# A gated linear scan inside a Perceiver kernel: blocks of 32 steps in place of 16

**Profiler page.** One profiled execution on the slowest core, in us unless ns is written; L12 is line 12 of the kernel. 1 busy time (PEld: TensorE's weight loads), 2 busy tenths in 40 slices (PEclk: granted clock), 3 DMA queues, 4 the chain that ended last, 5 costly groups with the idle time before them and its releaser, 6 DMA issues.

```text
span 2170.5 us, 40801 instructions
## 1 busy us (share of the span) xinstructions
PE 1955.3 (90%) x14060; PEld 1281.3 (59%) x14124; DVE 1469.7 (68%) x2021; ACT 1284.2 (59%) x2099; POOL 1030.1 (47%) x966
## 2 busy tenths in 40 slices
PE   6899999899997508899999999999999999987888
PEld 2654544554454404666677666686666776665866
DVE  4577774588876995577777777757677677764513
ACT  2477775377774801667767667656677676763311
POOL 3356564255660000267657657555675665662000
PEclk9999999999998557999999999999999999998659
DMA  8632326644312810000000000200000000002000
GB/s 291 176 63 48 62 94 204 174 102 91 86 27 98 279 66 14 34 1 8 7 7 7 7 0 7 85 8 1 8 7 7 7 7 0 7 0 96 1 0 10
DMA packets 63567, 119.39 MB, mean 55 GB/s; under 512 B 7901, under 2 KB 48112, under 8 KB 57712
## 3 DMA queue, kind: packets, MB, share of 16 engines
q1 hardware_dynamic: 63474, 118.19, 19.1%
HBM read 95.89 MB, written 22.28 MB: 54 GB/s over the span
## 4 chain that ended last, share of the span: by engine, by line
PE 78%; DVE 10%; DMA 3%; issue 3%; ACT 3%; POOL 1%; SPq 1%; ACTq 0%; DVEq 0%; POOLq 0%
PE proj_bank L1244 23%; PE turn_bank L1333 11%; PE score_bank L1320 7%; PE proj_bank L1133 5%; PE score_bank L1093 5%; PE proj_bank L1320 4%; PE turn_bank L1118 4%; PE turn_bank L1115 2%; DMA key_parts<-RK 2%; PE score_bank L1361 1%; PE proj_bank L1118 1%; DVE RS L344 1%; DVE RS L1670 1%; PE score_bank L1436 1%; ACT RK L812 1%
## 5 line engine op out<-in xcount | busy, mean ns | idle before, releaser
L725 POOL TENSOR_TENSOR RV<-RV,RS 128x512 f32<-128x512 f32 x480 | 612.3, 1276 | 67.1 <-ACT RS L905 30.0
L1584 DVE CUSTOM_DVE_ANT_0 RS<-score_bank,RS 128x1024 bf16<-128x1024 f32 x256 | 306.9, 1216 | 81.4 <-PE score_bank L1093 77.7
L1835 DVE TENSOR_TENSOR RS<-RS,turn_bank 128x1024 f32<-128x1024 f32 (+1 forms) x288 | 313.9, 1154 | 56.2 <-PE turn_bank L1264 56.2
L725 POOL TENSOR_TENSOR RV<-RS 128x512 f32<-128x512 f32 x32 | 41.0, 1282 | 539.6 <-ACT RS L905 539.6
L905 ACT ACTIVATE RS<-RS 128x1024 f32<-128x1024 f32 (+1 forms) x288 | 288.8, 1003 | 5.2 <-DVE RS L1835 4.4
L1333 PE MATMUL turn_bank<-RS,RV 128*64 128x256 f32 x2176 | 257.0, 385 | 7.0 <-DVE OA L1824 7.0
L1244 PE MATMUL proj_bank<-RK,RX 128*128 128x128 f32 x2048 | 240.7, 276 | 1.1 <-issue 1.1
L1244 PEld LDWEIGHTS proj_bank<-RK,RX 128*128 128x128 f32 x2048 | 236.1, 192 | 9.0 <-issue 7.3
L946 ACT ACTIVATE RS<-score_bank 128x1024 f32<-128x1024 f32 x192 | 179.4, 952 | 101.6 <-DVE WA L1812 51.1
L1244 PE MATMUL proj_bank<-RX,RK 128*64 128x512 f32 x1024 | 230.3, 592 | 2.0 <-ACT RK L893 1.2
L1810 DVE TENSOR_TENSOR WA<-score_bank,WA 128x1024 f32<-128x1024 f32 (+1 forms) x160 | 178.8, 1118 | 63.1 <-PE score_bank L1320 57.5
(11 more groups left out here) (270 smaller groups left out, 3217.9 us busy)
## 6 DMA issues: line engine op xcount, KB each, us to landing
RX<-ctx_dram SPq DMA_DIRECT2D x32, 512.0 KB, 5.0
key_parts<-RK SPq DMA_DIRECT2D x32, 384.0 KB, 4.0
RS<-key_parts SPq DMA_DIRECT2D x32, 384.0 KB, 4.7
RX<-ctxT_dram SPq DMA_DIRECT2D x8, 1024.0 KB, 10.4
RS<-mask_dram SPq DMA_DIRECT2D x8, 1024.0 KB, 8.1
RS<-maskT_dram SPq DMA_DIRECT2D x8, 1024.0 KB, 6.8
RS<-key_parts SPq DMA_DIRECT2D x32, 256.0 KB, 4.8
context_normed<-RX SPq DMA_DIRECT2D x16, 512.0 KB, 3.7
```

The lines of the kernel that those rows point to most:

```text
L725: pool.tensor_tensor(acc[:, u, :], bank_c(u, 0) if n == 1 else acc[:, u, :], bank_c(u, n), ALU.add)\
L1584: dve.tensor_tensor_reduce(unread[:, i % 2, :], [WIDE0, WIDE1][i % 2][:, :], maskb[:, t, c * 1024:(c + 1) * 1024], 1.0, NEG, ALU.add, ALU. ...
L1835: dve.tensor_tensor(x, x, TP[0][:, S:2 * S].unsqueeze(1).broadcast_to(list(x.shape)), ALU.add)\
```

**Old kernel.**

| what | us |
|---|---|
| median of 3 runs | 2174.47 (2173.83 to 2174.8) |
| the profiled execution | 2172.33, its span 2170.5 |

**Computes.**

```python
def _L0_attn_ref(x, A, Bp, Cp, Dp, Wg, bg, gamma, beta):
    gate = jax.nn.sigmoid(jnp.einsum('bld,ed->ble', x, Wg) + bg)
    xg = x * gate
    ...
    def step(s, xt):
        s = jnp.einsum('bdn,dnm->bdm', s, A) + xt[..., None] * Bp
        y = jnp.einsum('bdn,dn->bd', s, Cp) + Dp * xt
        return (s, y)
    s0 = jnp.zeros((Bsz, D, N), xg.dtype)
    _, ys = jax.lax.scan(step, s0, jnp.moveaxis(xg, 1, 0))
    y = jnp.moveaxis(ys, 0, 1) + xg
    mu = jnp.mean(y, axis=-1, keepdims=True)
    var = jnp.var(y, axis=-1, keepdims=True)
    return (y - mu) * jax.lax.rsqrt(var + LN_EPS) * gamma + beta
```

**Patch.** A block has 32 steps, so there are 8 blocks. POOL makes 31 and 32 vectors in place of 16 and 16, two for every head, and five squarings (40 quarters, 20 for each batch element, four of which come ahead of the heads) in place of four. The vectors from C go into a buffer of their own. POOL's 16 copies that reversed the in-term weights are gone: ACT copies them in two operations into an order in which a channel half, a state and then the 32 steps follow each other. The convolution has 33 taps for each half.

```diff
-TAU = 16
+TAU = 32
 NBK = S // TAU
-TAP_OPS = 10
+POWERS = 5
+IN_VALUES = 4
+QUARTERS = 4 * DC * POWERS // B
+FOLD_OPS = 1 + 4
+TAP_END = [FOLD_OPS * (TAU - 1 + QUARTERS), FOLD_OPS * (2 * TAU - 1 + 2 * QUARTERS)]
...
-        kU = QR[:, S + 512:].rearrange("p (j h n) -> p j h n", h=2, n=NST)
+        kB = QR[:, S + 512:].rearrange("p (j h n) -> p j h n", h=2, n=NST)
+        kC = WA[:, 0:2, :, :].rearrange("p a c d -> p (a c d)").rearrange("p (j h n) -> p j h n", h=2, n=NST)
...
-        kW = RS[:, 10784:11296].rearrange("p (j h n) -> p j h n", h=2, n=NST)
+        kW = RS[:, 10848:10848 + 2 * TAU * NST].rearrange("p (h n j) -> p h n j", h=2, n=NST)
...
                 t_, blocks(XG[:, m, bb, :], 0, NBK - 1).unsqueeze(2).broadcast_to([P, NBK - 1, NST, TAU]),
-                kW[:, :, m, :].rearrange("p j n -> p n j").unsqueeze(1).broadcast_to([P, NBK - 1, NST, TAU]), ALU.mult)
+                kW[:, m, :, :].unsqueeze(1).broadcast_to([P, NBK - 1, NST, TAU]), ALU.mult)
...
                 t_, ST[:, m, :, bb, :].unsqueeze(2).broadcast_to([P, NBK - 1, TAU, NST]),
-                kU[:, TAU + 1:, m, :].unsqueeze(1).broadcast_to([P, NBK - 1, TAU, NST]), ALU.mult)
+                kC[:, :, m, :].unsqueeze(1).broadcast_to([P, NBK - 1, TAU, NST]), ALU.mult)
...
+                def vector(j):
+
+                    src, dst = (kB[:, TAU - j, :, :], kB[:, TAU - 1 - j, :, :]) if b == 0 else \
+                        (kC[:, j - 1, :, :] if j else kB[:, TAU, :, :], kC[:, j, :, :])
+                    tap(lambda: pool.tensor_tensor(kTv, kA, src.unsqueeze(2).broadcast_to([P, 2, NST, NST]), ALU.mult))
+                    fold(kTv, dst)
+
+                def quarter(q):
+
+                    power, m, r_ = q // (4 * DC), q // 4 % DC, q % 4
+                    x = kP[:, power % 2 * 2 + m, :, :]
+                    square = kP[:, (1 - power % 2) * 2 + m, 4 * r_:4 * r_ + 4, :]
+                    tap(lambda: pool.tensor_tensor(
+                        kTs, x[:, 4 * r_:4 * r_ + 4, :].unsqueeze(2).broadcast_to([P, 4, NST, NST]),
+                        x.rearrange("p k m -> p m k").unsqueeze(1).broadcast_to([P, 4, NST, NST]), ALU.mult))
+                    fold(kTs, square)
+
+                quarters = list(range(b * QUARTERS, (b + 1) * QUARTERS))
+                vectors = list(range(1 - b, TAU))
+
+                pool.wait_ge(scan_in, 32 * b + 48)
+                pool.wait_ge(kp_l, b * NPK + NPK + 2)
+                for _ in range(IN_VALUES):
+                    quarter(quarters.pop(0))
...
                 values_a(0, 0)
...
-                with pool.Fori(0, 2) as i:
-                    for r_ in range(4):
-                        step(4 * i + r_, r_ % 2, i, i + 2, r_)
-                for r_ in range(7):
-                    step(8 + r_, r_ % 2, 2 + r_ // 4, r_ // 4, r_ % 4)
-                weights(15, 3, 1, 3)
-
-
-            pool.wait_ge(pa_x, QT * B)
-            pool.wait_ge(taps, B * H * TAP_OPS + ONE)
-            for j in range(TAU):
-                pool.tensor_copy(kW[:, j, :, :], kU[:, TAU - 1 - j, :, :]).then_inc(reversed_, 1)
+                for h in range(H):
+                    if h + 1 < H:
+                        pool.wait_ge(a_weighed, (b * H + h) * 4 + 2)
+                        pool.sem_inc(waited, 1)
+                        values_a(h + 1, (h + 1) % 2)
+                    for _ in range(2):
+                        if vectors:
+                            vector(vectors.pop(0))
+                    if quarters:
+                        quarter(quarters.pop(0))
...
+            act.wait_ge(taps, TAP_END[0] + ONE)
+            for m in range(DC):
+                act.activation(kW[:, m, :, :], kB[:, 0:TAU, m, :].rearrange("p j n -> p n j"), ACT.Copy)\
+                    .then_inc(turned_weights, 1)
             act.wait_ge(tile_ag, B * 8 * 4)
...
-            dve.wait_ge(reversed_, TAU)
...
+            dve.wait_ge(turned_weights, DC)
             made, summed = [], []
```

More of the change, by code:

```diff
@@ L92, in program @@
         WA = sb("WA", [P, 3, DC, D])
-        QR = sb("QR", [P, S + 2 * NST * NST + (2 * TAU + 1) * 2 * NST])
+        QR = sb("QR", [P, S + 2 * NST * NST + (TAU + 1) * 2 * NST])
         ident = sb("ident", [P, P])
@@ L233, in program @@
         conv, y_turn, y_norm, scan_done = sem("conv"), sem("y_turn"), sem("y_norm"), sem("scan_done")
-        reversed_ = sem("scan_reversed")
         y_done = sem("y_done")
+        turned_weights = sem("scan_weights_turned")
         tap_diag, tap_mm = sem("tap_diagonal"), sem("tap_mm")
@@ L322, in program @@
         kTs = kT.rearrange("p (n m k) -> p n m k", n=4, m=NST)
-        kW = RS[:, 10784:11296].rearrange("p (j h n) -> p j h n", h=2, n=NST)
[L325 to L330, removed]
+        kW = RS[:, 10848:10848 + 2 * TAU * NST].rearrange("p (h n j) -> p h n j", h=2, n=NST)
+        K16 = RS[:, 10784:10784 + 2 * TAU].rearrange("p (j h) -> p j h", h=2)
+        flat = [RS[:, i:i + (NBK - 1) * TAU * NST] for i in (0, 4096, 12288)]
+        terms_in = [v.rearrange("p (c n a) -> p c n a", c=NBK - 1, a=TAU) for v in flat]
+        terms = [v.rearrange("p (c a n) -> p c a n", c=NBK - 1, a=TAU) for v in flat]
+        ST = RS[:, 8192:8192 + DC * (NBK - 1) * B * NST].rearrange("p (m c b n) -> p m c b n", m=DC, c=NBK - 1, b=B)
         st_terms = RS[:, 9216:10240].rearrange("p (m b a n) -> p m b a n", m=DC, b=B, a=NST)
@@ L335, in program @@
         st_sums = RS[:, 10240:10304].rearrange("p (m b a) -> p m b a", m=DC, b=B)
-        y_sums = RS[:, 10304:10784].rearrange("p (i c j) -> p i c j", i=2, c=NBK - 1)
+        y_sums = RS[:, 10304:10304 + 2 * (NBK - 1) * TAU].rearrange("p (i c j) -> p i c j", i=2, c=NBK - 1)
         def blocks(v, lo, hi):
@@ L488, in _ @@
                     sp.wait_ge(qa_d, 32)
-                sp.wait_ge(taps, b * H * TAP_OPS + ONE)
+                if b:
+                    sp.wait_ge(taps, TAP_END[0] + ONE)
                 sp.dma_start(kA, a["AA"][bass.ds(b, 1), :, :, :, :].rearrange("b p h n m -> p (b h) n m"))\
                     .then_inc(scan_in, 16)
-                sp.dma_start(kU[:, bass.ds(b * TAU, 1), :, :], a["BC"][bass.ds(b, 1), :, :, :]
+                sp.dma_start(kB[:, bass.ds(TAU - 1 + b, 1), :, :], a["BC"][bass.ds(b, 1), :, :, :]
                              .rearrange("b p h n -> p b h n")).then_inc(scan_in, 16)
@@ L647, in _, with tap, fold @@
                             .then_inc(kp_l, 1)
+                made = [TAP_END[b - 1] if b else 0]
+                def tap(ins_of):
+                    if made[0]:
+                        pool.wait_ge(taps, made[0] + ONE)
+                    pool.sem_inc(waited, 1)
+                    ins_of().then_inc(taps, 1)
+                    made[0] += 1
+                def fold(t, out_):
+                    w = NST // 2
+                    while w:
+                        lo, hi = t[..., 0:w], t[..., w:2 * w]
+                        dst = lo if w > 1 else out_.unsqueeze(len(lo.shape) - 1)
+                        tap(lambda: pool.tensor_tensor(dst, lo, hi, ALU.add))
+                        w //= 2
+                def vector(j):
[17 more added lines that the diff above has]
+                    quarter(quarters.pop(0))
                 pool.wait_ge(mask_ready, 8 * b + 8)
@@ L713, in bank_c @@
+                assert not vectors and not quarters and made[0] == TAP_END[b]
             def bank_c(u, n):
@@ L849, in _ @@
                 act.activation(tap_ring[j % len(tap_ring)], ident[:, :], ACT.Copy,
-                               scale=cols[:, C_DP + m:C_DP + m + 1] if k == 0 else K16[:, k - 1, m:m + 1])\
+                               scale=cols[:, C_DP + m:C_DP + m + 1] if k == 0 else K16[:, TAU - k, m:m + 1])\
                     .then_inc(tap_diag, 1)
@@ L1548, in _ @@
             for b in range(B):
-                dve.wait_ge(taps, b * H * TAP_OPS + ONE)
-                dve.sem_inc(waited, 1)
+                if b:
+                    dve.wait_ge(taps, TAP_END[0] + ONE)
+                    dve.sem_inc(waited, 1)
                 for i in range(NPK // 4):
@@ L1635, in scan @@
                 return count[0]
-            dve.wait_ge(reversed_, TAU)
-            k_terms = st_terms.rearrange("p m b a n -> p (m b a n)")[:, 0:512].rearrange("p (j h n) -> p j h n", h=2, n=NST)
-            n_ = scan(dve.tensor_tensor(k_terms, kU[:, 0:TAU, :, :],
-                                        kU[:, TAU:TAU + 1, :, :].rearrange("p j h n -> p (j h) n").unsqueeze(1)
+            dve.wait_ge(taps, TAP_END[-1] + ONE)
+            k_terms = st_terms.rearrange("p m b a n -> p (m b a n)").rearrange("p (j h n) -> p j h n", h=2, n=NST)
+            n_ = scan(dve.tensor_tensor(k_terms, kB[:, 0:TAU, :, :],
+                                        kB[:, TAU:TAU + 1, :, :].rearrange("p j h n -> p (j h) n").unsqueeze(1)
                                         .broadcast_to([P, TAU, 2, NST]), ALU.mult))
@@ L1651, in in_sum @@
                 dve.wait_ge(conv, made[i])
```

(6 more changed lines are left out.)

**Predicted.** DVE alone bounds the scan; 26.2 + 12 + 3.3 less 1 puts its end 40.5 us earlier, but PE with ACT then leads, so 2174.5 - 38 = 2136.5. Predicted 2137 us, range 2130 to 2149.

**After the run.** Faster: a run takes 1.6% less time than it did.

| | before | after |
|---|---|---|
| median of four runs each, us | 2174.64 (2173.83 to 2175.49) | 2137.60 (2137.17 to 2143.68) |
| ratio after / before | | 0.9843, 95% interval 0.9831 to 0.9855 |
| span of the profiled execution, us | 2170.5 | 2135.4 |

What follows compares the result with a forecast made beforehand.

Steps and rivals of the forecast that it cites:

- Fewer steps of the recurrence: Gated scan on DVE: 6 state recurrence steps in place of 14, at 3.28 us each, take off 26.2 us.
- Contiguous in-term weights: DVE's scan: contiguous reads cut the in-term product from 6.92 to about 3.9 us, four times, 12 us; otherwise about 2147.
- Twice the taps: PE and ACT beside the scan: 66 taps for 34, tiles 16.5 us later, turned near 769, leading by about 1 us.
- The sum of the two ends: End of the scan: from 809 before to DVE near 768 and tiles near 769 after; 38 us taken off.
- POOL, just full, expected to hold nobody: Attention heads: one more vector per head, 3.8 us, just fills POOL's 3.78 us idle time; no stretch expected.
- Nothing given back behind the scan: After the scan: the whole 38 us reaches the kernel's end, with no loss behind it.
- The way to a slower kernel: Attention heads: full POOL holds each of 32 heads 1.5 us, 48 us, giving 2185; chance of slower 0.04.

**Why the prediction was right, and where it was too simple.**

The prediction said 2137 us for a kernel that took 2137.6, a gain of 37.0 us over 2174.6. The main cause: in the scan PE had turned its last tile and then waited 56.20 us for DVE, and the change shortened DVE's scan by 40.4 us (125.2 to 84.8), so far that PE and ACT now end last. DVE's last operation ends 40.7 us earlier (767.0 in place of 807.7), the transposes of y, which carry the scan's result on, start 38.2 us earlier. Point by point:

- **Fewer steps of the recurrence, 26.2 us expected.** It took 8 x 3.28 us away. With eight such steps put back into the new kernel the time to the transposes of y grew by 23.9 us, the rest vanishing in the 2.7 us that DVE is ahead of the tiles, and the kernel took 24.6 us longer by the ratios. This is the larger part of the gain.
- **Contiguous in-term weights, 12 us expected for the product.** It fell from 6.91 to 3.88 us, four times: 12.1 us. The old order put back into the new kernel gave 6.41 us and cost 8.0 us in the stage, where the prediction had about 10 for it (2147 us in place of 2137); the new order alone in the old kernel gave 4.15 us and made it 10.9 us faster. So a part of the gain was to be had without larger blocks. In Advanced Engine Details and Errata, section Memory Cachelines, the Trainium skill has a penalty for reads of SBUF of which each falls into another 16-byte line. The trace agrees in kind: elements 128 bytes apart made a DVE product of 3584 elements 2.5 us longer.
- **Twice the taps, 16.5 us later tiles expected, done by about 769.** They began 17.1 us later (702.49 to 719.58), and the transposes of y followed them at 769.66. That ACT and PE would end last was right, but the 1 us that they were given measured 2.7: with half the number of taps PE waited for DVE again and the stage was 2.5 us shorter. As they end 2.7 us after DVE, a further cut of DVE's chain alone would bring nothing.
- **The sum of the two ends.** From the prediction's own ends, 809 for the scan before and 769 for the tiles after, it is 40 us, and it took 38 without saying why. Measured, the transposes of y had begun at 807.90 and begin at 769.66, so 38.2. That this term was met is in part luck.
- **POOL, just full, expected to hold nobody.** Its idle time before each head's copy went from 3.8 to 0.24 us, and all heads but one kept their 14.8 us; that one took 16.25, as a small operation of DVE stood still behind one of POOL (last section). With the squares beside the heads left out the kernel took 2137.0 us and no head was longer. With one more vector in each head it took 2219.0: the margin was read rightly, and it was all used.
- **Nothing given back behind the scan: this step was wrong, by 1.2 us of the medians.** The transposes of y start 38.2 us earlier, but the medians differ by 37.0 us and the profiled executions by only 35.1 us. The windows show where the first piece went. The same 16 score matmuls of attention C's first head took 2.00 us before and 3.79 after. These are the windows (stretch, length, busy us of PE PEld DVE ACT POOL, PEclk, DMA) around them, the old kernel's:

```profile
885.00:889.00 4.00, 3.45 (x32) 2.65 (x32) 1.96 (x2) 1.41 (x4) 0.00 (x0) 1.00 0.00 0
```

and the new one's:

```profile
841.00:847.00 6.00, 2.32 (x23) 1.46 (x23) 0.00 (x0) 4.71 (x10) 0.00 (x0) 0.90 0.00 0
847.00:851.00 4.00, 4.00 (x24) 3.07 (x24) 0.96 (x1) 0.32 (x2) 0.00 (x0) 0.50 0.00 0
```

PE had been busy for 2.3 of 6 us, then its granted clock fell to 0.50 (1.2 of 2.4 GHz), while in the old kernel it stayed at full speed in the same place after an idle stretch of the same kind (3.06 us busy of the 6 from 878 to 884). From this head's end on the lead is 36.6 us, through to the last of them (a reduction of the last head ran at 1930.4 before and at 1893.8 after). The other 1.5 us go after attention C: there the same 68 weighing matmuls take 9.79 us in place of 9.00. The dip does not come with blocks of 32 as such. The new kernel with the old order of the weights, in the same place and after an idle stretch of the same kind, shows none:

```profile
851.00:857.00 6.00, 3.06 (x24) 1.72 (x22) 0.00 (x0) 3.80 (x6) 0.00 (x0) 1.00 0.00 0
857.00:863.00 6.00, 4.45 (x46) 3.39 (x44) 2.62 (x3) 2.96 (x7) 0.00 (x0) 1.00 0.00 0
```

From the transposes of y to the end it took 1362.5 us, as long as the kernel before (1362.6); the new kernel took 1365.7, and the other five experiments 1364.2 to 1365.9. Why the clock fell in one and not in the other stays open, and one trace of each kernel cannot say whether it falls more often in one of them. So the total was met partly by luck: the sum gave 38.0 off and 2136.5 us, and what is given back stood in it as nothing.
- **The way to a slower kernel, 1.5 us on every head by a full POOL**, came about in one head of 32: 1.4 us.

**What to carry to other kernels.**

Where one engine alone ends a stage, count its operations by what they cost in the rows, and compare operations of the same size with each other: a product that takes 6.9 us beside one of 4.15 is a gain that needs no new algorithm. When work moves to the other engines of that stage and to an idle engine elsewhere, add up their chains too: here the tiles on PE and ACT ended 2.7 us after the shortened chain and POOL had 0.24 us left in a head, so the next doubling would meet both at once. When an experiment leaves work out, count the work and not the operations: half the taps were three quarters of the columns. Judge a gain where the stage ends, not by the total alone: the clock and the start of the stage move by some us from run to run.

**What was not expected of the hardware.**

- POOL's operations hold up very small operations of DVE. In the heads DVE casts two elements per partition (L1599 before, L1608 in the new kernel, L1609 with three vectors). In the kernel before, the view of that line has

```profile
L1599 DVE CAST QR<-nm x32: 170/418/1253, 98.6 to 640.3; 128x2 bf16<-128x2 f32 x32
```

and with three vectors in each head

```profile
L1609 DVE CAST QR<-nm x32: 170/399/2752, 99.6 to 715.3; 128x2 bf16<-128x2 f32 x32
```

(nanoseconds, least, median and greatest). A cast that can take 170 ns took up to 2752 ns, about the length of POOL's product of 1024 elements (2.8 us). In SBUF — State Buffer, section Who interferes with whom, the Trainium skill says that a cast of DVE may need the port pair it shares with GpSimd and then blocks for the other's whole instruction; these numbers fit that. In the new kernel the greatest was 191 ns although POOL was busier, so it is the moment that decides. But there the subtraction behind that cast (L1610), which reads two inputs of two elements, has

```profile
L1610 DVE TENSOR_TENSOR QR<-nm,QR x32: 168/168/2715, 97.4 to 640.8; 128x2 bf16<-128x2 f32 x32
```

and its longest one ends with POOL's product, while PE waits for it:

```profile
565.47 2.79 POOL L685 TENSOR_TENSOR RK<-RS 128x1024 f32<-128x1024 f32 x1 [0.18 <-POOL WA L670]
565.57 2.71 DVE L1610 TENSOR_TENSOR QR<-nm,QR 128x2 bf16<-128x2 f32 x1
568.34 0.23 PE L1110 MATMUL score_bank<-QR 128*32 128x128 bf16 x1 [1.34 <-DVE QR L1610]
```

This is the head of 16.25 us. The three other traces of kernels that keep two vectors and a quarter in each head, all with blocks of 32, have one such head too (16.26, 16.26 and 17.91 us) and a subtraction of 2.73 us. Without the squares the longest subtraction is 170 ns and no head is longer than 14.85 us. So this costs the new kernel 1.4 us.
- A copy by ACT that reads 128 bytes apart took 1.08 us for 512 elements (mean of two), where the form that reads and writes 16 elements in a row took 0.57 (1.14 for two).
- The time until the scan starts varied between runs of one and the same front part: DVE began the tap products at 682.21 in the new kernel and at 686.23 in the one with half the taps, and these two do not differ up to there. At the first copy of the values 2.9 us of this were there already (116.90 and 119.82).
